# One-head attention stage with joined weights and one stream across batches, and a 10 and 6 split of the last expert stage

### What does this kernel compute?

```python
# layer 2, attention
q = jnp.einsum('bse,ek->bsk', x, Wq)
k = jnp.einsum('bse,ek->bsk', x, Wk)
v = jnp.einsum('bse,ev->bsv', x, Wv)
scores = jnp.einsum('bqk,bsk->bqs', q, k)
scores = jnp.where(causal_mask[None, :, :], m_inf, scores)
attn = jax.nn.softmax(scores * DIM_K ** (-0.5), axis=-1)
out = jnp.einsum('bqs,bsv->bqv', attn, v)
return jnp.einsum('bqv,vo->bqo', out, Wo)

# layer 3, feed-forward (HIDDEN = 512, N_EXPERTS = 8, TOP_K = 2)
shared = new_gelu(xf @ Wfc_s + bfc_s) @ Wproj_s + bproj_s
probs = jax.nn.softmax(xf @ Wr, axis=-1)
topk_p, topk_i = jax.lax.top_k(probs, TOP_K)
topk_p = topk_p / jnp.sum(topk_p, axis=-1, keepdims=True)
gate = gate.at[jnp.arange(N)[:, None], topk_i].add(topk_p)
for e in range(N_EXPERTS):
    h = new_gelu(xf @ Wfc[e] + bfc[e]) @ Wproj[e] + bproj[e]
    routed = routed + h * gate[:, e:e + 1]
return (shared + routed)
```

### Which lines change?

In the one-head stage the weights are joined once, on the chip: one matrix from Wq and Wk (`wqk`) in place of two projections (the scores are then H with `wqk` applied against H itself, so that no q is made), and Wv Wo in place of the v and the Wo projection (the product with the probabilities is then the output). The three parts of work of neighbouring batches are woven together per row block: scores of batch i, transposes and products of batch i - 1, the last product of batch i - 2, keys and values of batch i + 1. The tile k has two buffers, v three, pt two, and the output PO two. The loops are unrolled over all batches, and the instruction order of all engines follows the same schedule. The bias is written over the maximum.

In the last expert stage the two parts hold 10 and 6 batches with 47 and 31 tiles. Of the 20 pairs of the first part, 18 are mixed within the loop over the tiles, one in about 1.35 tiles; the last two and the 12 pairs of the second part follow after it.

```diff
         w = sb("w", [P, 4, P])
-        hc = sb("hc", [P, S])
-        q, k = sb("q", [P, S]), sb("k", [P, S])
-        v = sb("v", [P, 2, NT, P])
-        neg, bias, total, inv = (sb(n, [P, 2, NT]) for n in ("neg", "bias", "total", "inv"))
+        wT = sb("wT", [P, 3, P])
+        wqk = sb("wqk", [P, P])
+        wvo = sb("wvo", [P, P])
+        k = sb("k", [P, 2, S])
+        v = sb("v", [P, 3, NT, P])
+        neg, total, inv = (sb(n, [P, 2, NT]) for n in ("neg", "total", "inv"))
         prob = sb("prob", [P, 2, NT, S])
-        pt = sb("pt", [P, NT, S])
-        c = sb("c", [P, S])
+        pt = sb("pt", [P, 2, NT, S])
         PJ, PA, PT, PO = (psum(n, [P, 2, S]) for n in ("PJ", "PA", "PT", "PO"))
...
+            for j in range(3):
+                tr = nc.tensor.transpose(PT[:, 0, j * P:(j + 1) * P], w[:, j], net.ident[:])
+            tr.then_inc(w_turned, 1)
+            pe.wait_ge(w_here, 1)
+            nc.tensor.matmul(PO[:, 0, 0:P], wT[:, 1], wT[:, 0], start=True, stop=True)
+            nc.tensor.matmul(PO[:, 0, P:2 * P], wT[:, 2], w[:, 3], start=True, stop=True).then_inc(w_made, 1)
+            pe.wait_ge(w_ready, 1)
+
+            def keys(b):
+                at_least(pe, k_out, b)
+                nc.tensor.matmul(PJ[:, 0], wqk[:], H[:, b], start=True, stop=True).then_inc(k_made, 1)
+
+            def values(b):
+                at_least(pe, v_out, b)
                 for t in range(NT):
-                    mm = nc.tensor.matmul(PJ[:, 0, t * P:(t + 1) * P], hc[:, t * P:(t + 1) * P], w[:, 2], start=True, stop=True)
-                mm.then_inc(proj.sem, 1)
-                k_out.wait(pe, b, 1)
+                    mm = nc.tensor.matmul(PJ[:, 1, t * P:(t + 1) * P], H[:, b, t * P:(t + 1) * P], wvo[:], start=True, stop=True)
+                mm.then_inc(v_made, 1)
+
+            def scores(b, t):
+                if t == 0:
+                    pe.wait_ge(k_out, b + 1)
+                at_least(pe, exped, NT * b + t - 1)
+                n = (t + 1) * P
+                nc.tensor.matmul(PA[:, t % 2, 0:n], H[:, b, t * P:n], k[:, b % 2, 0:n], start=True, stop=False)
+                nc.tensor.matmul(PA[:, t % 2, t * P:n], net.ident_b[:], net.mask_qk[:], start=False, stop=True).then_inc(scored, 1)
+
+            def turn(b, t):
+                pe.wait_ge(normed, NT * (b + 1))
+                at_least(pe, t_out, NT * b + t - 1)
+                for u in range(t, NT):
+                    tr = nc.tensor.transpose(PT[:, t % 2, u * P:(u + 1) * P], prob[:, b % 2, u, t * P:(t + 1) * P], net.ident[:])
+                tr.then_inc(turned, 1)
+
+            def product(b, t):
+                pe.wait_ge(t_out, NT * b + t + 1)
+                if t == 0:
+                    pe.wait_ge(v_out, b + 1)
+                    at_least(pe, x_done, b - 1)
+                mm = nc.tensor.matmul(PO[:, b % 2, t * P:], v[:, b % 3, t], pt[:, b % 2, t, t * P:], start=(t == 0), stop=(t == NT - 1))
+                if t == NT - 1:
+                    mm.then_inc(pv, 1)
+
+            keys(0)
+            values(0)
+            for i in range(B + 2):
                 for t in range(NT):
-                    exped.wait(pe, b, t - 1)
-                    nc.tensor.matmul(PA[:, t % 2, 0:(t + 1) * P], q[:, t * P:(t + 1) * P], k[:, 0:(t + 1) * P], start=True, stop=False)
-                    nc.tensor.matmul(PA[:, t % 2, t * P:(t + 1) * P], net.ident_b[:], net.mask_qk[:], start=False, stop=True
-                                     ).then_inc(scored.sem, 1)
-
-            def back(b, par):
-                for t in range(NT):
-                    t_out.wait(pe, b, t - 1)
-                    normed.wait(pe, b, 2 * NT)
-                    for u in range(t, NT):
-                        tr = nc.tensor.transpose(PT[:, t % 2, u * P:(u + 1) * P], prob[:, par, u, t * P:(t + 1) * P], net.ident[:])
-                    tr.then_inc(t_done.sem, 1)
-                for t in range(NT):
-                    t_out.wait(pe, b, t + 1)
-                    mm = nc.tensor.matmul(PO[:, 0, t * P:S], v[:, par, t], pt[:, t, t * P:S], start=(t == 0), stop=(t == NT - 1))
-                mm.then_inc(pv.sem, 1)
-                c_out.wait(pe, b, 1)
-                x_done.wait(pe, b - 1, 1)
-                nc.tensor.matmul(PO[:, 1], w[:, 3], c[:], start=True, stop=True).then_inc(o_done.sem, 1)
-            batches(pe, front, back)
+                    if i < B:
+                        scores(i, t)
+                    if 1 <= i <= B:
+                        turn(i - 1, t)
+                    if t and 1 <= i <= B:
+                        product(i - 1, t - 1)
+                    if t == 0 and i >= 2:
+                        product(i - 2, NT - 1)
+                    if t == 0 and i + 1 < B:
+                        keys(i + 1)
+                    if t == 2 and i + 1 < B:
+                        values(i + 1)
 
...
         @block.scalar
         def _(act):
-            def front(b, par):
-                proj.wait(act, b - 1, 2)
-                nc.scalar.activation(hc[:], H[:, b], ACT.Copy).then_inc(h_here.sem, 1)
-                proj.wait(act, b, 1)
-                scored.wait(act, b - 1, NT)
-                nc.scalar.activation(q[:], PJ[:, 0], ACT.Copy).then_inc(q_out.sem, 1)
-                proj.wait(act, b, 2)
-                pv.wait(act, b - 2, 1)
-                nc.scalar.activation(v[:, par].rearrange("p t n -> p (t n)"), PJ[:, 0], ACT.Copy).then_inc(v_out.sem, 1)
+            act.wait_ge(w_turned, 1)
+            nc.scalar.activation(wT[:].rearrange("p j n -> p (j n)"), PT[:, 0, 0:3 * P], ACT.Copy).then_inc(w_here, 1)
+
+            def keys_out(b):
+                act.wait_ge(k_made, b + 1)
+                at_least(act, scored, NT * (b - 1))
+                nc.scalar.activation(k[:, b % 2], PJ[:, 0], ACT.Copy).then_inc(k_out, 1)
+
+            def values_out(b):
+                act.wait_ge(v_made, b + 1)
+                at_least(act, pv, b - 2)
+                nc.scalar.activation(v[:, b % 3].rearrange("p t n -> p (t n)"), PJ[:, 1], ACT.Copy).then_inc(v_out, 1)
+
+            def exp(b, t):
+                act.wait_ge(biased, NT * b + t + 1)
+                at_least(act, turned, NT * (b - 1))
+                n = (t + 1) * P
+                nc.scalar.activation(prob[:, b % 2, t, 0:n], PA[:, t % 2, 0:n], ACT.Exp, scale=scale,
+                                     bias=neg[:, b % 2, t:t + 1], accum_out=total[:, b % 2, t:t + 1]).then_inc(exped, 1)
+
+            keys_out(0)
+            values_out(0)
+            for i in range(B):
                 for t in range(NT):
-                    maxed.wait(act, b, 2 * t + 2)
-                    t_done.wait(act, b - 2, NT)
-                    nc.scalar.activation(prob[:, par, t, 0:(t + 1) * P], PA[:, t % 2, 0:(t + 1) * P], ACT.Exp, scale=scale,
-                                         bias=bias[:, par, t:t + 1], accum_out=total[:, par, t:t + 1]).then_inc(exped.sem, 1)
-
-            def back(b, par):
-                pv.wait(act, b, 1)
-                o_done.wait(act, b - 1, 1)
-                nc.scalar.activation(c[:], PO[:, 0], ACT.Copy).then_inc(c_out.sem, 1)
-
-
-            for b in range(3):
-                front(b, b % 2)
-                if b:
-                    back(b - 1, (b - 1) % 2)
-            front(3, 1)
-            back(2, 0)
-            with act.Fori(2, B // 2) as pair:
-                for par in range(2):
-                    front(pair * 2 + par, par)
-                    back(pair * 2 + (par - 1), 1 - par)
-            back(B - 1, 1)
+                    exp(i, t)
+                    if t == 0 and i + 1 < B:
+                        keys_out(i + 1)
+                    if t == 2 and i + 1 < B:
+                        values_out(i + 1)
 
         @block.vector
         def _(dve):
-            def front(b, par):
-                proj.wait(dve, b, 1)
-                scored.wait(dve, b - 1, NT)
-                nc.vector.tensor_copy(k[:], PJ[:, 1]).then_inc(k_out.sem, 1)
+            dve.wait_ge(w_made, 1)
+            nc.vector.tensor_copy(wqk[:], PO[:, 0, 0:P])
+            nc.vector.tensor_copy(wvo[:], PO[:, 0, P:2 * P]).then_inc(w_ready, 1)
+
+            def maximum(b, t):
+                dve.wait_ge(scored, NT * b + t + 1)
+                at_least(dve, exped, NT * (b - 1))
+                nc.vector.tensor_reduce(neg[:, b % 2, t:t + 1], PA[:, t % 2, 0:(t + 1) * P], AX, ALU.max, negate=True).then_inc(maxed, 1)
+                dve.wait_ge(maxed, NT * b + t + 1)
+                nc.vector.tensor_scalar(neg[:, b % 2, t:t + 1], neg[:, b % 2, t:t + 1], scale, None, ALU.mult).then_inc(biased, 1)
+
+            def normalise(b, t):
+                dve.wait_ge(exped, NT * b + t + 1)
+                nc.vector.reciprocal(inv[:, b % 2, t:t + 1], total[:, b % 2, t:t + 1]).then_inc(inverted, 1)
+                dve.wait_ge(inverted, NT * b + t + 1)
+                pr = prob[:, b % 2, t, 0:(t + 1) * P]
```

(166 more changed lines are left out.)

7 lines of the change are left out of this document (removed).

### Where does the old version spend its time?

The page is one execution under the profiler, slowest core; times in us unless marked ns, Lnnn a source line. Parts: engine busy times, 40 slices in busy tenths (PEclk is TensorE's granted clock), DMA queues, the critical chain, the costliest instruction groups (busy, mean ns, idle before and its releaser), DMA issues. The chain is left out here.

```text
span 6460.1 us, 119418 instructions
## 1 busy us (share of the span) xinstructions
PE 5181.0 (80%) x38243; PEld 2655.5 (41%) x38243; DVE 3534.7 (55%) x5646; ACT 3143.4 (49%) x7099; POOL 2550.2 (39%) x2162
## 2 busy tenths in 40 slices
PE   5999789688876999988999998665316999976894
PEld 2444234243333665643566663333101222232683
DVE  5777422476645666643665654446326988921233
ACT  1666633266663555642565652324002877852452
POOL 3333100322206777841787860004574222116135
PEclk6999889799997999998999999887556999977997
DMA  3343111233320000011000000002102333211132
GB/s 94 106 109 106 41 46 49 61 95 96 96 50 19 7 7 8 6 63 33 8 6 6 5 3 4 2 0 63 32 10 58 95 84 94 76 46 44 47 84 84
DMA packets 317739, 313.44 MB, mean 49 GB/s; under 512 B 85382, under 2 KB 242722, under 8 KB 315298
## 3 DMA queue, kind: packets, MB, share of 16 engines
q1 hardware_dynamic: 300834, 285.80, 16.0%
q0 software_dynamic: 16384, 20.69, 1.1%
HBM read 172.15 MB, written 136.32 MB: 48 GB/s over the span
## 5 line engine op out<-in xcount | busy, mean ns | idle before, releaser
L714 ACT ACTIVATE a_prob<-a_PB 128x512 f32<-128x512 f32 x2304 | 1252.1, 596 | 526.0 <-PE a_PB L590 391.4
L638 PE MATMUL a_PO<-a_prob,a_V 128*32 128x256 f32 (+3 forms) x8192 | 723.9, 426 | 20.1 <-ACT a_cn L687 19.9
L822 DVE TENSOR_REDUCE a_blocks<-a_PA 128x8 f32<-128x1024 f32 x512 | 608.8, 1216 | 137.2 <-PE a_PA L590 136.9
L825 DVE TENSOR_REDUCE a_neg<-a_PA 128x2 f32<-128x1024 f32 x512 | 592.1, 1214 | 57.1 <-PE a_PA L603 57.1
L603 PE MATMUL a_PA<-a_KS,a_QS 48*128 48x512 bf16 (+3 forms) x3072 | 478.1, 350 | 159.9 <-DVE a_blocks L822 44.7
L2395 DVE TENSOR_REDUCE f1a_neg<-f1a_PA 128x2 f32<-128x384 f32 (+1 forms) x512 | 267.1, 522 | 479.1 <-PE f1a_PA L2197 467.0
L2325 POOL TENSOR_TENSOR f1a_prob<-f1a_prob,f1a_inv 128x384 f32<-128x384 f32 (+1 forms) x512 | 394.6, 773 | 318.6 <-DVE f1a_inv L2399 318.6
L620 PE MATMUL a_PB<-a_QS,a_KS 51*128 51x512 bf16 (+3 forms) x3072 | 453.2, 332 | 70.3 <-ACT a_prob L714 42.6
L2289 ACT ACTIVATE f1a_pt<-f1a_PT 128x512 f32<-128x512 f32 (+1 forms) x512 | 278.4, 544 | 360.7 <-PE f1a_PT L2206 357.4
L2282 ACT ACTIVATE f1a_prob<-f1a_PA,f1a_neg 128x192 f32<-128x192 f32 (+1 forms) x1024 | 405.5, 404 | 95.4 <-DVE f1a_neg L2395 95.0
L603 PEld LDWEIGHTS a_PA<-a_KS,a_QS 48*128 48x128 bf16 x3072 | 120.0, 95 | 701.2 <-issue 336.2
(11 more groups left out here) (441 smaller groups left out, 10423.4 us busy)
## 6 DMA issues: line engine op xcount, KB each, us to landing
a_spill<-a_qkp SPq DMA_DIRECT2D x576, 128.0 KB, 2.4
a_QS<-a_spill SPq DMA_DIRECT2D x384, 96.0 KB, 2.6
a_KS<-a_spill SPq DMA_DIRECT2D x384, 96.0 KB, 2.7
a_raw<-a_cn SPq DMA_DIRECT2D x192, 72.0 KB
f_rows<-tokens_in SPq DMA_DIRECT2D x78, 128.0 KB
tokens_out<-f_rows SPq DMA_DIRECT2D x78, 128.0 KB
tokens_in<-f1g_zero SPq DMA_DIRECT2D x9, 1024.0 KB, 13.6
a_heads<-a_raw SPq DMA_DIRECT2D x32, 256.0 KB, 3.2
```

Source lines behind the costliest of these rows:

```text
L638: mm = nc.tensor.matmul(PO[32 * j:32 * j + 32, first:last], V[:, par, t, 8 * e + pr], prob[:, k % st.ring, e, c + first - q0:c + last - q0 ...
L714: nc.scalar.activation(prob[:, k % st.ring, e], PB[:, ring_b.slot(0, ("b", s, e))], ACT.Exp, scale=scale).then_inc(pb_used, 1)
L822: nc.vector.tensor_reduce(to, of, AX, ALU.max).then_inc(pa_used, 1)
L825: nc.vector.tensor_reduce(neg[:, t, pr], PA[:, bank:bank + 2], AX, ALU.max, negate=True).then_inc(pa_used, 1)
```

### How long did it take before?

| | before |
|---|---|
| median of 3 runs | 6441.95 us (6441.53 to 6444.32) |
| profiled execution: its own time, its span | 6461.92 us, 6460.1 us |
| TensorE (PE) busy | 5181.0 us, 80% |
| VectorE (DVE) busy | 3534.7 us, 55% |
| ScalarE (ACT) busy | 3143.4 us, 49% |
| GpSimd (POOL) busy | 2550.2 us, 39% |
| granted TensorE clock, mean | 0.885 |

### What was predicted before the run?

The prediction took one batch's chain through the engines to bound the one-head stage, with no engine full. It summed -96 (one-head stage), -22 (expert tail) and +2 (gathers) to -116 us: 6326 us, range 6295 to 6358 us.

### Faster or slower?

The kernel now needs 1.8% less time.

| | before | after |
|---|---|---|
| median | 6440.97 us (8 runs) | 6327.22 us (6320.31 to 6335.76, 8 runs) |
| ratio to before | 1 | 0.9824, 95% interval 0.9813 to 0.9835 |
| profiled execution: its own time, its span | 6461.92, 6460.1 us | 6338.57, 6336.8 us |
| one-head stage, its first TensorE instruction to the next stage's | 4091.5 to 4373.5: 282.0 us | 4092.4 to 4253.9: 161.5 us |
| last expert stage, its first TensorE instruction to the end of the span | 5778.6 on: 681.5 us | 5652.4 on: 684.4 us |

The kernel is 1.8% faster, 113 us by the ratio. The change touches two stages and only one of them became shorter: the one-head stage by 120.5 us, while the last expert stage became 2.9 us longer. The other stages, whose code is the same, make up the rest of the 123.3 us between the two spans.

The account below looks back on a forecast made before the run.

Parts of the forecast that it names:

- a one-head stage shorter by 96 us: One-head stage: 6.5 us saved on each of 16 batches, 104 us, less 8 us for joining weights, fill and drain.
- a tail of the expert stage shorter by 22 us: Last expert stage: four fewer pairs start behind the last store, at 5.62 us a pair.
- 2 us of cost in the loop over the tiles: Last expert stage: gathers that now run beside the loop may cost 2 us.
- how long a batch of before takes: One-head stage before the change: 18.7 us a batch, read from 4239.66 to 4258.34 us.
- TensorE's busy time in a batch after: One-head stage after the change: about 10.7 us of TensorE work stay in each batch.
- The waits: One-head stage after the change: 1.5 us of waits a batch put on 10.7 us of work, giving 12.2 us.
- the 2.4 us forecast: One-head stage: TensorE work removed per batch, a 512-column projection (0.6 us for each of two passes) and Wo projection (1.2 us).
- The 8 us that the sum gave back: One-head stage: joining the weights and a longer fill and drain cost 8 us of the 104 us saved.
- the strongest way to a slower time: Late-fetched unrolled one-head streams add 9 us a batch, denser gathers 20 us in the tile loop: 6490 us; slower 0.02.

### Why was the prediction right, and three of its terms were not?

The forecast was 6326 us, the measured median 6327 us, and the direction was right. The sum was made of a one-head stage shorter by 96 us, a tail of the expert stage shorter by 22 us, and 2 us of cost in the loop over the tiles. The first term was too small by 24 us and the last by 23 us, and they cancelled; that the total came within 1 us is luck. Two of the mis-sized terms lie in the one-head stage (how long a batch of before takes, and TensorE's busy time in a batch after), the third is the cost in the loop.

**The main cause of the measured gain is the one-head stage**, 282.0 us before and 161.5 us after. Three kernels with parts of the change divide its 120.5 us: with the loops unrolled alone the stage took 269.9 us (-12), with the weights joined as well, in the old order, 215.2 us (-55), and with the batches woven, 161.5 us (-54). The joined weights and the weaving are worth about the same. The last step is the new order together with the deeper buffers and the move of k's copy from VectorE to ScalarE, which were not timed apart. The 12 us of the unrolling are read from the stage; the whole kernel with it was 15 us slower than before (ratio 1.0023, 1.0010 to 1.0035), which its profile does not explain. The Trainium skill, in the page "Runtime: NRT & Kernel Launch", section "Instruction fetch mechanics", says that a taken branch may break the sequential fetch of instructions; no run here separates such a fetch from the other costs of a loop, and all of them together are the 12 us.

**The waits were sized right, the busy time was not.** The prediction put 12.2 us on a batch: 10.7 us of TensorE work and 1.5 us of waits. Measured were 9.3 us: 16.65 of 20 us busy, which is 7.7 us, and 1.6 us of waits. It also took 18.7 us for a batch of before from two neighbouring batches. From the first addition to X at 4119.6 us to the fifteenth at 4365.7 us the mean is 17.6 us: nine of the fourteen distances are 16.9 to 17.2 us and five are 17.8 to 19.3 us, and the distance read was one of the long ones. That alone made the forecast saving 1.1 x 16 = 18 us too large and hid a part of what follows. TensorE's busy time of 17.6 us is 34.93 / 50 x 17.6 = 12.3 us. From there:

| | a batch | TensorE busy | waits | granted clock |
|---|---|---|---|---|
| before | 17.6 us | 12.3 us | 5.3 us | 0.90 |
| loops unrolled | 16.9 us | 11.9 us | 5.0 us | 0.89 |
| and weights joined, old order | 13.2 us | 9.7 us | 3.5 us | 0.90 |
| and batches woven (after) | 9.3 us | 7.7 us | 1.6 us | 1.00 |

The two removed products took 2.2 us off the busy time, near the 2.4 us forecast. The step that failed is that the rest of the work was carried over at its old price. Weaving takes no TensorE instruction away, and still the busy time falls from 9.7 to 7.7 us, with the granted clock going from 0.90 to 1.00, that is, from parts at 1.2 GHz to 2.4 GHz throughout. The clock is the larger part of this fall, but not all of it. A form of matmul that all four kernels have shows it: the product of the probabilities with v, 128x512, has a mean of 1040 ns before, 900 ns unrolled, 795 ns joined in the old order, and 625 ns woven. In the old order TensorE waits at the back part of each batch, and the matmuls at the lower clock stand behind these waits; in the timeline of before the transposes at 4250.4 us come after 3.0 us of idle time, and the eight products right behind them take 4.49 us at a granted clock of 0.50. In the other batches they take 3.4 to 4.5 us, and in the last one, at a clock of 1.00, 2.32 us:

```profile
4250.42 0.94 PE L1150 MATMUL a_PT<-ident,a_prob 128*128 128x128 f32 x3 [3.04 <-DVE a_pt L1221]
...
4251.15 4.49 PE L1154 MATMUL a_PO<-a_pt,a_v 128*128 128x512 f32 x8
```

In the woven stream the longest wait ahead of the transposes was 1.7 us, and the stretches from 4122 to 4242 us all show a clock of 1.00. The Trainium skill, "TensorE: Matmul & The Clock Gate", part 1, says that the clock gate is set by how busy the array has been recently. The traces agree: in the three kernels with the old order, with waits of 2.8 to 3.1 us ahead of the last transposes of a batch, the mean is 0.89 or 0.90, and in the woven stream it is 1.00.

What the clock costs can be read inside one kernel, the one with joined weights in the old order. Two of its batches, from the transposes of one to those of the next, with the same work in them (the columns are those of the stretches above; the granted clock is third from the end):

```profile
4159.87:4171.60 11.73, 8.40 (x43) 5.25 (x41) 7.57 (x22) 3.07 (x10) 0.00 (x0) 1.00 0.00 1
4184.95:4198.36 13.41, 10.10 (x42) 5.96 (x41) 7.56 (x22) 3.06 (x10) 0.00 (x0) 0.87 0.00 0
```

At the full clock a batch of the old order takes 11.7 us in place of the mean of 13.2. So of the 3.9 us that weaving took from a batch, about 1.5 are the clock. The other 2.4 us are 1.7 us of waits (3.3 to 1.6) and 0.7 us of busy time at the same full clock (8.4 to 7.7), whose cause no run here takes apart.

The 8 us that the sum gave back for joining the weights and a longer fill and drain were about 12: 16 batches of 9.3 us leave 12.7 us of the 161.5, and 16 of 17.6 left 0.4 us of the 282.0.

**What sets the pace now is TensorE's work and one hand-over in series.** A batch's last scores end at 4161.96 us, and its first transposes start 2.5 us later, when its last probabilities are normalised. TensorE fills 0.8 us of that with work of the neighbours and waits for the rest:

```profile
4161.74 0.22 PE L1131 MATMUL a_PA<-mask_qk,ident_b 128*128 128x128 bf16 x1
...
4164.46 0.66 PE L1137 MATMUL a_PT<-ident,a_prob 128*128 128x128 f32 x4 [1.67 <-DVE a_prob L1216]
```

The remaining 6.8 us are TensorE's own work. With the keys product done two more times in each batch, ahead of the later scores, a batch took 11.0 us, 1.7 us more, and the stage 27.0 us more. None of it passed under the wait, which stayed at 1.7 us. That shows that work at this place is paid in full; it does not show that a faster hand-over would bring nothing.

**The tail was sized right.** Four pairs fewer behind the last tile at 5.62 us each were forecast as 22 us; 104.4 us became 82.2 us.

**The cost in the loop was not.** The prediction gave 2 us to the gathers that run beside the tiles; the loop went from 302.6 us to 327.5 us. With the split of 10 and 6 batches alone the kernel was slower than before by a ratio of 1.0017 (1.0003 to 1.0031): the tail 23.8 us shorter, the loop 32.8 us longer. The cause is that GpSimd issues the gathers in long runs without a pause; in the changed kernel runs of 16, 12, 4, 8, 8, 4, 12 and 12. The lengths repeat: the loop took 300.8 to 304.4 us in three kernels with the old split, and 327.5 to 335.4 us in three with the new one. In halves of 8 batches, one pair in two tiles, the four gathers of a pair come each 7.7 us and take 4 x 1.3 = 5.2 us to issue; in the new split a pair is wanted each 1.35 tiles, 5.1 us at the 3.74 us of a tile that nothing holds up (288.0 / 77), so the pauses between the pairs go. Two kernels that change this alone, with the tiles and pairs of before, show it: with the 16 pairs of the first half mixed one in 1.35 tiles the loop took 330.1 us (ratio 1.0045, 1.0028 to 1.0061), and with the first 16 gathers held to four at a time, 288.0 us (ratio 0.9983, 0.9970 to 0.9996), with TensorE busy throughout. The traces also show that it is no shortage of DMA bandwidth: the stretch that went from 191 to 286 TensorE instructions in 40 us moved more data after that, 106 against 83 GB/s.

The prediction had named denser gathers as a part of the strongest way to a slower time, with 20 us in the loop. That part came true (24.9 us). The other part, unrolled streams that are not fetched in time, did not: the woven batches keep to 9.3 us each.

**What stays open** is what the held-up engines wait for. The gaps are on TensorE, ScalarE and VectorE at once, some even inside a group of matmuls without a wait, and begin some 9 to 12 us into a run of gathers. The releasers that the profile names for ScalarE and VectorE there are transfers of an earlier stage, so they do not tell. Code that arrives late is a rival that is not excluded: the profile's two instruction queues moved 4 packets in the stretch of before that lost time and 4 in the next one that did not, which says nothing of when they arrived. Nor was a kernel tried that has the split of 10 and 6 and pauses between the gathers; one pair in 5.1 us leaves no room for them, so it would need fewer pairs in the loop and a longer tail.

### What carries over to other kernels?

Before carrying an engine's busy time over to a new order of the work, look at the granted clock in the same rows: filling TensorE's waits paid twice, with 1.7 us of each batch for the waits and about 1.5 us for the matmuls at the lower clock that stood behind them. Indirect DMAs that run "beside" a busy loop are not free even with the DMA engines 70% idle: issue them a few at a time with pauses, and compare instructions per stretch with and without them. When two parts of a change are timed together, time each alone; here one hid the loss of the other, and a total within 1 us of the forecast hid errors of 24 and 23 us.

### What did the runs show of the hardware that was not expected?

- Runs of 8 to 16 indirect DMAs issued by GpSimd one each 1.3 us slow TensorE, ScalarE and VectorE: 167 to 230 TensorE instructions in 40 us in place of 283. Runs of four with pauses of 2 to 3 us cost nothing that can be seen (286).
- The same mechanism may be at work in the scatters ahead of the loop: in the kernel before TensorE was busy 46.68 of 95 us (5915 to 6010 us) while GpSimd issued scatters without a pause, and 38.46 of 40 us right after. That was only seen, not tested. The Trainium skill, "SBUF — State Buffer", in the part on who interferes with whom, describes the opposite direction, that VectorE's fast copies keep GpSimd from writing descriptors. No run here shows it; here it is the other engines that stop while GpSimd goes on.
- The 16-head stage of layer 3, whose code is the same in all kernels, took 839.1 to 854.8 us in the profiles of eight of them. So a difference of about 10 us (0.15%) between whole kernels is not proof of anything in the stage that was changed; the times of the stage itself are.
